# TensorE's loops written out in straight code, the loops of the other engines kept

## The edit

Each `pe.Fori` in TensorE's program becomes a Python `for`, so that the same instructions, with constants for the indices and the semaphore values, stand one behind another. The six loops cover groups 2 to 7 of layer 0's self attention, both output projections, the query projection, the batches of the cross attention and, by the new argument `unrolled`, the feed-forward blocks. The loops of all other engines stay, and `blocks` is called with `False` for them.

```diff
-        def blocks(engine, step):
+        def blocks(engine, step, unrolled):
...
-            with engine.Fori(0, loops) as i:
-                for j in range(6):
-                    step(i * 6 + 8 + j, i + 1, 2 + j, kinds[j % 3], i * 2 + 3 + j // 3 - (j % 3 == 2))
+            if unrolled:
+                for m in range(8, 8 + 6 * loops):
+                    single(m)
+            else:
+                with engine.Fori(0, loops) as i:
+                    for j in range(6):
+                        step(i * 6 + 8 + j, i + 1, 2 + j, kinds[j % 3], i * 2 + 3 + j // 3 - (j % 3 == 2))
...
-            with pe.Fori(2, NKV) as g:
+            for g in range(2, NKV):
                 group(g)
...
-            with pe.Fori(1, NH // NO - 1) as ho:
+            for ho in range(1, NH // NO - 1):
                 for r in range(NO):
                     oproj(ho * NO + r, r)
...
-            with pe.Fori(1, NH // NQ) as hq:
+            for hq in range(1, NH // NQ):
                 for r in range(NQ):
                     qstep(hq * NQ + r, r, True, True)
...
-            with pe.Fori(0, B // 2 - 1) as bp:
+            for bp in range(0, B // 2 - 1):
                 for i in range(2):
                     batch(bp * 2 + (1 + i), 1 - i, True)
...
-            with pe.Fori(NH // 2 // NO, NH // NO - 1) as ho:
+            for ho in range(NH // 2 // NO, NH // NO - 1):
                 for r in range(NO):
                     oproj4(ho * NO + r, r, False)
...
-            blocks(pe, gstep)
+            blocks(pe, gstep, True)
...
-            blocks(ve, gstep)
+            blocks(ve, gstep, False)
```

More of the change, by code:

```diff
@@ L1956, in gstep @@
                     nc.scalar.activation(ginh[par], gint, ACT.Copy).then_inc(s["g_inh"], 1)
-            blocks(act, gstep)
+            blocks(act, gstep, False)
             finish(6)
@@ L2083, in _ @@
             ln_root(pool, 5)
-            blocks(pool, gstep)
+            blocks(pool, gstep, False)
 def tables():
```

## What the kernel has to compute

```python
# layer 0, self attention: 32 query heads, 8 key/value heads of 128, 4-bit weights
w = (qw.astype(float32) - 8) * repeat(scales, 128, axis=0)
q, k, v = x @ wq, x @ wk, x @ wv        # rope on q and k, causal softmax
x = x + attention(q, k, v) @ wo
# layer 1, cross attention: 16 batches of 512 context rows, same head counts
q = rmsnorm(x @ Wq.T) ; k = rmsnorm(ctx @ Wk.T) ; v = ctx @ Wv.T
x = x + softmax(q @ k.T * scale + mask) @ v @ Wo.T
# layer 1, feed-forward, 1376 wide, packed 4-bit weights
x = x + (silu(x @ gate) * (x @ up)) @ down
```

## Baseline

| | before |
|---|---|
| median of 3 runs | 1799.36 us (1797.54 to 1801.14) |
| profiled execution | 1794.18 us |
| its span in the trace | 1792.4 us |
| TensorE busy, matmuls / weight loads | 1555.0 us (87%), 10841 / 756.6 us (42%), 10841 |
| VectorE busy | 1155.3 us (64%) |
| ScalarE busy | 976.9 us (55%) |
| GpSimd busy | 551.8 us (31%) |
| mean granted TensorE clock | 0.936 of full speed |
| chain of work that ended last, by engine | PE 65%, DVE 12%, issue 10%, POOL 7% |
| queue q8, instruction | 87 packets, 1.43 MB |
| queue q14, instruction | 26 packets, 0.21 MB |

### Its profile

How to read it: one execution, slowest core, us unless ns; L and a number is a source line. 1 busy time by engine, 2 the same in 40 slices (tenths; PEclk the granted TensorE clock), 3 DMA queues, 4 the chain that set the end, 5 groups by cost and what they waited for, 6 DMA issues and landing times.

```text
span 1792.4 us, 31062 instructions
## 1 busy us (share of the span) xinstructions
PE 1555.0 (87%) x10841; PEld 756.6 (42%) x10841; DVE 1155.3 (64%) x2025; ACT 976.9 (55%) x1745; POOL 551.8 (31%) x393
## 2 busy tenths in 40 slices
PE   3578777897999999999999999999999969745897
PEld 1235444343343444444444444444444434433332
DVE  6989998666764554555555555455455522787797
ACT  3567675343995564564646646466465522273343
POOL 0267774001874221221212212122221100352232
PEclk9898888997999999999999999999999989866999
DMA  6734342761221221332213222132221243200241
GB/s 213 280 106 130 117 130 70 234 208 54 76 87 37 59 50 47 71 70 50 48 49 71 65 55 48 49 71 60 61 48 36 48 140 111 62 1 10 79 115 59
DMA packets 194365, 151.16 MB, mean 84 GB/s; under 512 B 143133, under 2 KB 147357, under 8 KB 191821
## 3 DMA queue, kind: packets, MB, share of 16 engines
q1 hardware_dynamic: 193724, 148.48, 30.3%
q10 hardware_dynamic: 528, 1.05, 0.2%
HBM read 114.89 MB, written 1.05 MB: 65 GB/s over the span
## 4 chain that ended last, share of the span: by engine, by line
PE 65%; DVE 12%; issue 10%; POOL 7%; DMA 3%; ACT 2%; SPq 0%; POOLq 0%; DVEq 0%; ACTq 0%
PE bank L522 19%; PE bank L523 19%; PE bank L524 19%; PE bank L766 5%; POOL area L1994 2%; DMA area<-in_ctx 2%; POOL Ql L2017 1%; POOL Ql L2077 1%; PE bank L751 1%; DVE area L1071 1%; DVE Ql L1114 1%; DVE area L1078 1%; PE bank L506 1%; POOL area L1977 1%; POOL area L1988 1%
## 5 line engine op out<-in xcount | busy, mean ns | idle before, releaser
L522 PE MATMUL bank<-area 128*128 128x512 f16 (+3 forms) x1792 | 496.4, 310 | 25.8 <-issue 17.0
L524 PE MATMUL bank<-area 128*128 128x512 f16 (+3 forms) x1792 | 497.4, 309 | 0.0
L523 PE MATMUL bank<-area 128*128 128x512 f16 (+3 forms) x1792 | 497.2, 309 | 0.0
L2043 POOL TENSOR_TENSOR area<-area 128x512 f16<-128x512 f32 x128 | 148.1, 1157 | 640.7 <-ACT area L1779 640.7
L522 PEld LDWEIGHTS bank<-area 128*128 128x128 f16 (+1 forms) x1792 | 164.9, 98 | 184.7 <-issue 69.0
L1278 DVE SCALAR_TENSOR_TENSOR area<-bank,area 128x512 f16<-128x512 f32 x128 | 88.6, 692 | 207.1 <-ACT area L1780 207.1
L524 PEld LDWEIGHTS bank<-area 128*128 128x128 f16 (+1 forms) x1792 | 165.0, 98 | 123.8 <-issue 5.4
L523 PEld LDWEIGHTS bank<-area 128*128 128x128 f16 (+1 forms) x1792 | 165.2, 98 | 112.6 <-issue 4.1
L1281 DVE SCALAR_TENSOR_TENSOR area<-bank,area 128x512 f16<-128x512 f32 x128 | 88.4, 691 | 185.5 <-ACT area L1784 185.5
L1784 ACT ACTIVATE area<-bank 128x512 f16<-128x512 f32 x128 | 76.4, 597 | 235.5 <-PE bank L524 234.8
L1778 ACT ACTIVATE area<-bank 128x512 f16<-128x512 f32 x128 | 79.8, 623 | 142.1 <-PE bank L524 142.1
(11 more groups left out here) (246 smaller groups left out, 3025.3 us busy)
## 6 DMA issues: line engine op xcount, KB each, us to landing
area<-in_ctx SPq DMA_DIRECT2D x16, 1024.0 KB, 9.0
xn<-in_ctxT SPq DMA_DIRECT2D x16, 1024.0 KB, 5.0
Qh<-in_g_q SPq DMA_DIRECT2D x33, 256.0 KB, 2.6
area<-in_qw_q SPq DMA_DIRECT2D x32, 256.0 KB, 2.7
area<-in_scales_q SPq DMA_DIRECT2D x32, 256.0 KB, 3.4
area<-in_qw_o SPq DMA_DIRECT2D x32, 256.0 KB, 4.1
area<-in_scales_o SPq DMA_DIRECT2D x32, 256.0 KB, 5.3
area<-in_Wq SPq DMA_DIRECT2D x32, 256.0 KB, 2.7
```

The costliest lines, as they stand in the source:

```text
L522: nc.tensor.matmul(ps, lh, rh, start=first, stop=False)
L523: nc.tensor.matmul(ps, lh, rl, start=False, stop=False)
L524: return nc.tensor.matmul(ps, ll, rh, start=False, stop=last)
L2043: pool.tensor_tensor(ksql[:, j, :], ksq[j % 2], ksqh[:, j, :], ALU.subtract).then_inc(s["q_sql"], 1)
```

## Expected

The prediction took TensorE to be the limit in the second (cross) attention, and subtracted six gaps of 4.38 us, 26.3 us, from 1799.36 us to get 1773.1 us. It forecast 1773 us, range 1765 to 1787.

## Timing with the edit

The edit saved 1.5% of the run time.

The kernel with TensorE's loops written out takes 1771.64 us (median of 4 runs, 1769.61 to 1775.28), against 1799.98 us of the kernel before measured with it (1797.54 to 1801.14, 4 runs). The ratio is 0.9847, with a 95% interval of 0.9827 to 0.9866: it is faster by 28.3 us (24 to 31 by the interval). The profiled execution took 1771.14 us, with a span of 1769.4 us, 23.0 us shorter than that of before.

What follows compares the result with a forecast made beforehand.

Steps and rivals of the forecast that it cites:

- the term for the gaps: Cross attention's batch loop, TensorE: six gaps of 4.38 us each, idle plus slower-clocked matmuls, 26.3 us to be saved.
- Putting the gaps down to the jump: Cross attention's batch loop: six issue gaps, as many as seven passes have jumps back, so the jump causes them; 4.38 us each.
- The reading that loop passes are fetched anew: TensorE's instruction queue q8: 87 packets, one per about 250 matmuls and weight loads, look like loop passes already fetched anew.
- straight code would not need much more reading: TensorE's written-out code: passes seem fetched anew already, and 112.70 us without a jump back ran busy throughout, without a hitch.
- Next to nothing from the other loops: First attention's group loop and feed-forward loop: VectorE busy, TensorE's savings waited away; projection loops 0 to 2 us.
- The rival, straight code that stalls twice per pass: Batch loop written out: fetched worse, 12 stalls of 4.38 us instead of six, 1825.7 us; slower had chance 0.05.

## Afterwards

### Why the prediction was right, and where its reasoning was not

The prediction was 1773 us (1765 to 1787), and 1771.64 us was measured. The main cause of the outcome is that TensorE no longer stops to read code again at six jumps back in the cross attention's batch loop, 6 x 4.38 = 26.3 us. With that loop alone written out the kernel took 1769.73 us; with all loops kept and the code only moved by 128 idle instructions it took 1767.41 us, against 1798 to 1799 us for the kernel before.

**The size of the term for the gaps, 26.3 us, was right.** It was taken from the distance of the gaps (112.72 us) less the distance of two straight batches (108.34 us), and so held both the idle 2.5 to 3.2 us and the matmuls after it, which ran at a granted clock near the lower of the two levels (0.53 of 2.4 GHz in the 2.50 us after the first gap). The batch stage shrank from 868.62 to 842.31 us, by 26.31 us; the six gaps cost 4.18 to 4.71 us each. The sum of the six idle times alone, 17.0 us, would have been too small by a third.

**Putting the gaps down to the jump was right for this program and incomplete as a cause.** A jump back (the branch from the end of a pass to the head of the loop's body) costs nothing that shows while its target is still in the buffer: six tiny loops put into the straight code left the batch stage at 842.32 us, and with all other loops written out and the batch loop kept, the six jumps over the full body left it at 842.32 us too. The gap comes with reading the body again: 51 packets of code against 1 between 710 and 1370 us. That the code had been pushed out of a buffer by then is the reading that fits. A body across seven packets of 16 KB was kept and one across eight was not, and the same 1,666 instructions came to lie one way or the other by the length of the code ahead of them: in the kernel before, 128 idle instructions took the gaps away, and in the kernel with only the batch loop kept, 102 brought them back (1768.68 to 1796.54 us). If the packet read ahead needs room as well, eight packets of room explain both, and the nine packets read for each jump; the buffer's size itself no run measured. The Trainium skill, "Runtime: NRT & Kernel Launch", section "Instruction fetch mechanics", gives TensorE an instruction memory of 128 KiB that is refilled in 16 KiB blocks, which is eight of them. The seven-against-eight result agrees with that size. The same section also speaks of a window of two pages, outside of which a taken branch has to wait for its target. For TensorE the runs say otherwise: a jump back over seven packets was free.

**The reading that loop passes are fetched anew was right only for the batch loop.** It came from 87 packets of code, one for about 250 matmuls and weight loads executed. The 87 were near the number that all executed instructions of TensorE fill (22,880, or 89.4 packets) by a coincidence of two things. The program of before is 34 packets long, and six passes at nine packets each came on top (34 + 54 = 88). The five short loops were not read anew: with only the batch loop straight, the queue had 71 packets for a program of 71.5, against 85 with all of them straight. The conclusion that was drawn, that straight code would not need much more reading, held (85 packets against 87).

**Next to nothing from the other loops was right.** In the windows of the two stages that VectorE holds up its busy time stayed at 154.29 and 60.83 us. Outside the batches the profiled execution was not faster but 3.3 us slower (927.1 against 923.8 us), which in one execution of each can be noise: over all traces the same rest is 923.8 to 924.9 us in the three kernels that keep the other five loops, and 923.8 to 928.0 in the five that write them out. The kernel with all loops kept and the code moved (1767.41 us) lies below the one with all written out (1771.64 us), but their ratios to the kernel before overlap (0.9799 to 0.9848 and 0.9827 to 0.9866). Whether straight code costs a few us elsewhere is open.

**The rival, straight code that stalls twice per pass (1825.7 us), did not come.** From 593.5 to 818.9 us TensorE is busy in 225.4 of 225.4 us of straight code, while q8 goes on delivering it (38 packets from 710 to 1370 us).

One expectation of the experiments failed: from the theory of a price for every jump the kernel with all loops but the batch loop written out was expected at 1797 to 1801 us, and it took 1768.68 us. It was that miss, and 48 packets in its q8 row, that led to the position.

### What to carry to other kernels

When TensorE shows issue gaps at equal distances, count the packets of its instruction queue against the length of its program: more packets than the program has means that loop bodies are read again. Then the cure need not be straight code: idle instructions ahead of the loop, so that it touches one packet less, gave the same (128 of them, 1798.62 to 1767.41 us, of which the six gaps are 26.3 us; the rest of the 31.2 stays unexplained). A shorter body should do it too, but was not tried. The reverse holds when two kernels are compared whose loop body is near this length: an edit ahead of the loop can move it over a boundary and change the time (by 1.6% here) for a reason that has nothing to do with the edit.

### What the hardware showed that was not expected

The time of a kernel depended on where a loop's code lies: two programs that differ by 102 idle instructions took 1768.68 and 1796.54 us, with 48 and 102 packets in q8. And a body twice as long (3,328 instructions across 14 packets) paid the same for each jump, 2.70 and 2.86 us idle, as the eight-packet body did with 2.54 to 3.18 us. TensorE resumes when the first of the code has come, and the rest is read while it works: in the kernel before, the DMA view has one packet of q8 in the first gap (705.3 to 708.6 us), and eight in the rest of that pass (708.6 to 818 us):

```profile
q8 instruction: 1, 0.02, 1.8%
...
q8 instruction: 8, 0.13, 0.5%
```
